# A gated cross-attention block with a mixture of experts: plain fp32 down products, and the routing weights multiplied in on VectorE

## What was changed

- `SPLIT` is an empty list, so all 36 downs are plain fp32. `ah` and `al` are no longer made, and `w_hi` and `w_lo` hold only the gate and the up weights (`WS` = 2).
- `scale(d)` stands in VectorE's queue instead of GpSimd's, in the same form.
- `act(i)` from slot 18 on waits for down i - 18 instead of its `al`.
- `LAG`, `AT`, `ROUTER_PACE`, `SCALE_AT` and `SCALE_AHEAD` have new numbers.

```
-LAG = [8, 8, 9, 8, 9, 8, 8, 7, 7, 7, 6, ...
+LAG = [9, 1, 9, 7, 10, 5, 3, 1, 7, 7, 2, ...
-    "keep_warm": [-31, -20, -20, -18, -16, -16, -10, -5, -5, -2],
+    "keep_warm": [-35, -12, -18, -16, -18, -20, -5, -6, -9, -4],
-ROUTER_PACE = [3, 4, 3, 5]
-WHOLE = range(34, SLOTS)
+ROUTER_PACE = [4, 3, 2, 4]
+SPLIT = []
-SCALE_AT, SCALE_AHEAD = 0, 4
+SCALE_AT, SCALE_AHEAD = 3, 1
+WS = 3 if SPLIT else 2
...
-        w_hi = sb("w_hi", [P, KB, 3, P], F32R)
-        w_lo = sb("w_lo", [P, KB, 3, P], F32R)
+        w_hi = sb("w_hi", [P, KB, WS, P], F32R)
+        w_lo = sb("w_lo", [P, KB, WS, P], F32R)
...
             def gate_up(i):
                 dve.wait_ge(sg_ready, i + 1)
                 dve.wait_ge(u_done, i + 1)
-                if i >= RING:
-                    dve.wait_ge(al_ready, i - RING + 1)
+                if i >= RING and i - RING in SPLIT:
+                    dve.wait_ge(al_ready, splits_before(i - RING) + 1)
+                elif i >= RING:
+                    dve.wait_ge(down_done, i - RING + 1)
...
+            def scale(d):
+                b, k = place(d)
+                if k == 0:
+                    return
+                for n, (k0, _) in enumerate(CB_CHUNKS):
+                    if k == k0:
+                        dve.wait_ge(cb_in[b % 2][n], 32 * (b // 2 + 1))
+                dve.wait_ge(act_ready, d + 1)
+                dve.tensor_tensor(act[:, d % RING], act[:, d % RING], cb[:, b % 2, k - 1], ALU.mult).then_inc(act_scaled, 1)
...
-                        if d not in WHOLE:
+                        if d in SPLIT:
                             split_act_lo(d)
+                for i in slot_at(t, SCALE_AT):
+                    ahead = max(DOWNS[min(i + SCALE_AHEAD, SLOTS)], default=-1) + 1
+                    for d in range(scaled, ahead):
+                        scale(d)
+                    scaled = max(scaled, ahead)
...
-                if d in WHOLE:
+                if d not in SPLIT:
                     if k:
                         pe.wait_ge(act_scaled, scaled_before(d))
```

More of the change, by code:

```diff
@@ L61 @@
 AT = {
-    "ctxT": [-68],
-    "keep_warm": [-31, -20, -20, -18, -16, -16, -10, -5, -5, -2],
[L65 to L105, removed]
-}
-ROUTER_PACE = [3, 4, 3, 5]
-WHOLE = range(34, SLOTS)
+    "ctxT": [-61],
+    "keep_warm": [-35, -12, -18, -16, -18, -20, -5, -6, -9, -4],
+    "small": [-43],
+    "small_dve": [-20],
+    "gk_lo": [-8],
+    "w_hi": [-11, -11, -5, -3, -1, 3, 5, 6, 12],
@@ new lines @@
+    "w_lo": [-11, -2, 2, 2, 3, 4, 11, 11, 16],
+    "stats1": [-46, -44, -28, -4, 28],
+    "rstd1": [-62, -60, -50, -9, 55],
+    "norm1_dve": [-41, -39],
+    "norm1": [None, None, -13, 10, 40],
+    "T1": [-47, -24, -15, 11, 48],
+    "xnT": [-54, -29, -6, 10, 51],
+    "h": [-39, -24, -10, 12, 58],
+    "square": [-31, -25, -1, 14, 55],
+    "z": [-22, -19, 0, 18, 55],
+    "tanh": [-26, -17, 0, 18, 63],
+    "a": [-20, -17, 4, 24, 62],
+    "attend": [-20, -17, 8, 31, 66],
+    "residual": [-17, -9, 11, 31, 64],
@@ new lines @@
+    "stats2": [-10, -9, 12, 33, 65],
+    "rstd2": [-14, -11, 9, 42, 68],
+    "norm2_dve": [-5, -3],
+    "norm2": [None, None, 16, 36, 75],
+    "T2": [-8, -5, 22, 41, 77],
+    "x_hi": [-5, -3, 23, 40, 77],
+    "x_lo": [-2, -2, 25, 43, 76],
+    "logits_pe": [2, 28, 59, 90],
+    "logits_dve": [0, 34, 55, 87],
+    "logits": [1, 32, 58, 91],
+    "router": [6, 37, 57, 88],
+    "combT_pe": [24, 57, 68, 109],
+    "combT": [23, 54, 81, 114],
+    "y": [64, 101, 120, 168, 184],
+    "yT": [66, 105, 125, 188, 194],
@@ L291, in scaled_before, with splits_before @@
             return sum(1 for n in range(d + 1) if place(n)[1])
+        def splits_before(d):
+            return sum(1 for n in SPLIT if n < d)
         def tokens(u):
@@ L405, in split_lo @@
                 pool.wait_ge(w_hi_ready, k + 1)
[L406 to L417, removed]
+                pool.tensor_tensor(w_lo[:, k], w_raw[:, k, 0:WS], w_hi[:, k].bitcast(F32), ALU.subtract).then_inc(w_lo_ready, 1)
             pool.wait_ge(const_ready, 3)
-            scaled = 0
             for t in range(FIRST, LAST):
@@ L430, in _ @@
                     split_lo(k)
[L431 to L435, removed]
         @block.scalar
@@ L450, in split_hi @@
                 act_e.wait_ge(w_in[c], 48 if c == 0 else 80)
-                act_e.activation(w_hi[:, k], w_raw[:, k], ACT.Copy).then_inc(w_hi_ready, 1)
+                act_e.activation(w_hi[:, k], w_raw[:, k, 0:WS], ACT.Copy).then_inc(w_hi_ready, 1)
             def small_inputs():
@@ L521, in split_act_hi @@
                     act_e.wait_ge(act_ready, d + 1)
-                if d >= 2:
-                    act_e.wait_ge(down_done, d - 1)
-                act_e.activation(ah[:, d % 2], act[:, d % RING], ACT.Copy).then_inc(ah_ready, 1)
+                n = splits_before(d)
+                if n >= 2:
+                    act_e.wait_ge(down_done, SPLIT[n - 2] + 1)
+                act_e.activation(ah[:, n % 2], act[:, d % RING], ACT.Copy).then_inc(ah_ready, 1)
             def evac_y(v):
@@ L722, in _ @@
             dve.wait_ge(sentinels, 2)
+            scaled = 0
             for t in range(FIRST, LAST):
@@ L856, in down @@
                 else:
-                    pe.wait_ge(al_ready, d + 1)
-                    three(bank_y[:], k, 2, ah[:, d % 2], al[:, d % 2], first, last).then_inc(down_done, 1)
+                    n = splits_before(d)
+                    pe.wait_ge(al_ready, n + 1)
+                    three(bank_y[:], k, 2, ah[:, n % 2], al[:, n % 2], first, last).then_inc(down_done, 1)
                 reader["y"] = (y_ready, b + 1)
```

10 lines of the change are left out of this document (6 added, 4 removed).

## What the kernel has to compute

```
x = x + tanh(g_xattn) * xattn(layernorm(x), ctx)
    # h = xn @ ctx.T (77 columns), a = gelu(h, tanh form), a @ ctx
x = x + tanh(g_ffn) * moe(layernorm(x))
    # scores = sigmoid(xn @ gate_kernel), + bias; 16 experts in 4 groups,
    # best 2 groups by the sum of their two best, best 4 experts among them,
    # weights normalised and times 2.5 -> combine[token, expert]
    # y = sum_e combine[:, e] * ((silu(xn @ w_gate[e]) * (xn @ w_up[e])) @ w_down[e])
    # + shared expert: (silu(xn @ sw_gate) * (xn @ sw_up)) @ sw_down
```

## Where the time went without the edit

| | |
|---|---|
| time, median of 2 runs | 133.67 us (133.48 to 133.85) |
| the profiled execution | 133.2 us |
| its span, first to last instruction | 131.5 us |
| mean granted TensorE clock | 0.96 of full |
| TensorE matmuls busy | 108.7 us (83%), 492 records |
| VectorE busy | 104.1 us (79%) |
| ScalarE busy | 69.7 us (53%) |
| GpSimd busy | 69.0 us (53%) |
| chain that ended last | TensorE 39%, VectorE 33%, DMA 11%, GpSimd 4% |

### Profiler output for the unedited kernel

The page is one execution under the profiler, slowest core; times in us unless marked ns, Lnnn a source line. Parts: engine busy times, 40 slices in busy tenths (PEclk is TensorE's granted clock), DMA queues, the critical chain, the costliest instruction groups (busy, mean ns, idle before and its releaser), DMA issues.

```text
span 131.5 us, 1848 instructions
## 1 busy us (share of the span) xinstructions
PE 108.7 (83%) x492; PEld 83.2 (63%) x492; DVE 104.1 (79%) x300; ACT 69.7 (53%) x141; POOL 69.0 (53%) x83
## 2 busy tenths in 40 slices
PE   4779969978995899960999999975869899797881
PEld 4639848845883668620778878754547688685630
DVE  0575776999999995999999865999997944984912
ACT  4159457859453688650374768443354717265320
POOL 2546799380016899994210593716355526709700
PEclk9975699999999999999589999999999999999999
DMA  3699600000059912795000024893000259740002
GB/s 95 148 230 275 163 2 0 5 0 0 12 155 229 224 35 92 226 216 118 0 0 0 0 90 134 223 222 64 2 0 2 90 188 199 210 126 0 0 0 80
DMA packets 12985, 12.68 MB, mean 96 GB/s; under 512 B 5627, under 2 KB 8111, under 8 KB 12975
## 3 DMA queue, kind: packets, MB, share of 16 engines
q1 hardware_dynamic: 12656, 12.41, 37.4%
q10 hardware_dynamic: 319, 0.16, 0.4%
HBM read 11.38 MB, written 1.18 MB: 96 GB/s over the span
## 4 chain that ended last, share of the span: by engine, by line
PE 39%; DVE 33%; DMA 11%; issue 5%; POOL 4%; SPq 3%; ACT 3%; DVEq 0%; ACTq 0%; POOLq 0%
DVE al L709 8%; DMA cb<-combine_weights 7%; DVE act L705 4%; PE bank_y L818 4%; POOL act L417 3%; SPq L346 3%; PE bank_g L818 3%; PE bank_y L820 3%; PE bank_y L819 3%; PE bank_g L819 3%; PE bank_g L820 3%; PE bank_u L820 3%; PE bank_u L818 2%; PE bank_u L819 2%; PE bank_h L794 2%
## 5 line engine op out<-in xcount | busy, mean ns | idle before, releaser
L417 POOL TENSOR_TENSOR act<-act,cb 128x512 f32<-128x512 f32 x32 | 44.5, 1410 | 34.7 <-DMA cb<-combine_weights 23.2
L709 DVE TENSOR_TENSOR al<-act,ah 128x512 fp32r<-128x512 f32 x34 | 31.2, 934 | 4.2 <-ACT ah L524 3.9
L524 ACT ACTIVATE ah<-act 128x512 fp32r<-128x512 f32 x34 | 21.1, 627 | 20.1 <-PE bank_y L820 15.7
L705 DVE TENSOR_TENSOR act<-sg,bank_u 128x512 f32<-128x512 f32 x36 | 24.4, 679 | 6.7 <-PE bank_u L820 3.7
L514 ACT ACTIVATE sg<-bank_g 128x512 f32<-128x512 f32 x36 | 21.3, 594 | 12.5 <-PE bank_g L820 12.0
L818 PE MATMUL bank_y<-ah,w_lo 128*128 128x512 f32 x34 | 15.4, 453 | 12.1 <-DVE al L709 12.1
L818 PEld LDWEIGHTS bank_y<-ah,w_lo 128*128 128x128 f32 x34 | 6.5, 192 | 18.1 <-DVE al L709 14.8
L818 PE MATMUL bank_g<-xh,w_lo 128*128 128x512 f32 (+1 forms) x37 | 15.8, 428 | 0.0
L820 PE MATMUL bank_g<-xl,w_hi 128*128 128x512 f32 (+1 forms) x37 | 14.6, 394 | 0.0
L819 PE MATMUL bank_g<-xh,w_hi 128*128 128x512 f32 (+1 forms) x37 | 14.6, 394 | 0.0
L818 PE MATMUL bank_u<-xh,w_lo 128*128 128x512 f32 (+1 forms) x37 | 14.4, 390 | 0.0
(11 more groups left out here) (102 smaller groups left out, 186.1 us busy)
## 6 DMA issues: line engine op xcount, KB each, us to landing
cb<-combine_weights SPq DMA_DIRECT2D x8, 512.0 KB, 8.1
cb<-combine_weights SPq DMA_DIRECT2D x16, 128.0 KB, 2.9
cb<-combine_weights SPq DMA_DIRECT2D x8, 256.0 KB, 4.1
xt<-in_x_dram SPq DMA_DIRECT2D x3, 256.0 KB, 3.9
out_dram<-ot SPq DMA_DIRECT2D x3, 256.0 KB, 2.0
w_raw<-in_L_ffn_w_gate_dram SPq DMA_DIRECT2D x4, 128.0 KB, 3.4
w_raw<-in_L_ffn_w_up_dram SPq DMA_DIRECT2D x4, 128.0 KB, 3.7
w_raw<-in_L_ffn_w_down_dram SPq DMA_DIRECT2D x2, 256.0 KB, 4.2
```

Source lines behind the costliest of these rows:

```text
L417: pool.tensor_tensor(act[:, d % RING], act[:, d % RING], cb[:, b % 2, k - 1], ALU.mult).then_inc(act_scaled, 1)
L524: act_e.activation(ah[:, d % 2], act[:, d % RING], ACT.Copy).then_inc(ah_ready, 1)
L705: dve.tensor_tensor(act[:, i % RING], sg[:, i % 3], bank_u[i % 2][:], ALU.mult).then_inc(act_ready, 1)
L709: dve.tensor_tensor(al[:, d % 2], act[:, d % RING], ah[:, d % 2].bitcast(F32), ALU.subtract).then_inc(al_ready, 1)
```

## Forecast, written ahead of the run

TensorE waiting for VectorE's `al` cost 12.1 us; afterwards TensorE bounds: slot 1 at 20.7, 91.9 work and 5.5 stalls end the loop at 118.1; the end, 1.7 around and 0.5 to the median give 124.4 us, range 120.5 to 130.0.

## On the chip

The edit saved 8.9% of the run time.

The changed kernel takes **121.27 us** (median of 11 runs, 119.57 to 123.21); the kernel before took 133.67 (131.28 to 137.38 over the 10 runs measured beside it). The ratio is 0.911, 95% interval 0.902 to 0.920: faster. Both kernels have fast and slow executions; a ratio with an interval is formed from the fast ones alone, a median holds all of them. The forecast was 124.4 us in a range of 120.5 to 130.0. The profiled execution took 119.71 us with a span of 118.0.

A forecast was written before the change was run, and what follows sets the result against it.

The forecast's parts named there:

- likeliest case: Whole kernel: 124.4 us, its own range 122 to 127, chance 45%.
- the rival of 14%: In the loop nothing stalls but the end: 1.4 us of stalls instead of 5.5, 120.3 us; chance 14%.
- Bound: In the loop TensorE becomes the bound, with 91.9 us of work; VectorE has some 82 us.
- Split removed: 34 down products made plain: VectorE loses 31.2 us of `al`, TensorE pays 5.6 us more, at 0.865 each.
- The rival of 0.93: Plain down products cost 0.93 us each instead of 0.865: 126.7 us; chance 10%.
- Scaling at 0.60: 32 scalings moved to VectorE's queue at 0.60 us each, 19.2 us in all.
- GpSimd holds VectorE up: Before the change, GpSimd's two-input scaling lengthens VectorE's operations: `al` from 659 to 1769 ns, router steps about 1 us.
- The wait for `cb`, 1.5 us: VectorE's scalings wait for `cb` to land, which costs the loop 0.5 to 3 us, taken as 1.5.
- The end, 1.4 us: Before the last seven downs TensorE waits for the last `act`, one scaling and semaphores: 1.4 us.
- Small gaps, 2.6 us: TensorE's small gaps in the loop shrink from 5.7 to 2.6 us, as fewer hang on VectorE.
- Start, 0.8 us: Fewer warm-ups before `attend(1)` bring slot 1 forward by 0.8 us, bounds 0 and 1.0.

The follow-up runs named there:

- e4: Changed kernel with the scaling put back on GpSimd, plain down products and new tables kept: 124.94 us.
- e10: Changed kernel's code with the tables of before, every third down product (4, 7, ... 31) split again, scalings one slot earlier: 121.82 us.
- e1: Kernel before with all down products plain and the scaling on VectorE, order tables of before: 120.70 us.
- e2: Kernel before with only the split removed; scaling stays on GpSimd, tables of before: 121.62 us.
- e9: The changed kernel measured once more, unaltered: 121.96 us, beside 135.57 for the kernel before.
- e6: Changed kernel plus an extra GpSimd product of two 128x512 tiles, read by nobody, in slots 3 to 34: 139.05 us, ratio to before 1.044.

## Review

### Why the prediction was right, and where it was off

The time (121.27 against 124.4) lies in the range, but below the likeliest case's own 122 to 127, and nearer to the rival of 14% (120.3 us, 1.4 us of stalls): the stalls were 2.9 us, not 5.5. By its steps:

- **Bound.** TensorE becomes the bound: held. Its work by the prediction's prices, 91.9 us, fills all but 2.9 us of the loop. But VectorE is close behind: with 13.8 us less work on TensorE the loop fell by 7.6 us only.
- **Split removed.** VectorE loses `al`, TensorE pays 0.865 a piece: held. The 14 records of the last burst take 6.28 us, and eight of them 3.44 to 3.59 us on the chain, so 0.43 to 0.45 a record. The rival of 0.93 did not come. The Trainium skill's "FP8 and Floating Point Precision" (section TensorE Precision Notes) states four passes for true FP32; at one sixth of a slot a pass, an estimate, that is this 0.93, and the trace has 0.86 to 0.87.
- **Scaling at 0.60.** Held: 0.60 apart, and VectorE at 84.4 us against some 82.
- **GpSimd holds VectorE up.** The mechanism was right, its weight was not. The prediction took it as the reason why `al` is late. Without it, TensorE still waits 6.4 us for `al`; with it but without the split, stalls are 3.8 us. The split itself, by its chain and its load on VectorE, weighed more.
- **The wait for `cb`, 1.5 us.** This step failed: no wait at all, in any of the four rounds. SyncE's write of `comb` and VectorE's scalings in round 0 of the changed kernel:

```profile
32.00 0.51 SPq L336 DMA_DIRECT2D combine_weights<-combT  x1
...
37.51 0.68 DVE L713 TENSOR_TENSOR act<-act,cb 128x512 f32<-128x512 f32 x1
...
41.72 1.29 DVE L713 TENSOR_TENSOR act<-act,cb 128x512 f32<-128x512 f32 x2
...
48.56 2.49 DVE L713 TENSOR_TENSOR act<-act,cb 128x512 f32<-128x512 f32 x4
```

The transpose of `comb` starts at 31.39. Chunk 0 was wanted 6.0 us behind it (`act(8)` ends at 37.38), chunk 2 with the second scaling of the second row at 10.9, chunk 3 with the second of the third row at 17.8; the prediction had 5.6, 10.4 and 16. So VectorE asks later than it thought. The landing times were less wrong: in e4, where GpSimd's waits show them, chunk 0 of round 0 came 5.3 us behind the write, as forecast, and chunk 3 14.7 instead of 15.9. For chunk 0 this leaves 0.1 us. That it never waited is partly luck, and in e10, with the scalings a slot earlier, VectorE did wait.
- **The end, 1.4 us.** Held to 0.04 us.
- **Small gaps, 2.6 us.** Mis-sized: 2.9 of stalls less 1.44 leave 1.5. The 2.6 had no row of its own; it was a guess at what would be left of 5.7.
- **Start, 0.8 us.** The profile shows 2.35 us, but the same kernel profiled again shows 21.46 - 20.60 = 0.86. What the tables give there lies under the spread of the start.

The three misses (`cb` 1.5, gaps 1.1, start 1.5) all made the forecast too long, so none hid another. They add up to 4.1 us, and 123.9 - 4.1 = 119.8 is the profiled time of 119.71. The median is 1.5 us above that; the second profile of this kernel, with the later start, took 121.16 us.

### What to carry to other kernels

Before a product is split to save TensorE a fifth of its time, count what its extra operands cost the engines that feed it: here 0.165 us saved on TensorE took 0.69 us of VectorE, 0.63 of ScalarE and a chain of four links, and plain products, which cost TensorE 5.6 us more in all, were worth 10 us. Price an operation's move by what it does to its neighbours, too: an operation of GpSimd on SBUF tiles added up to 1.1 of its own 1.3 us to VectorE's operations with two SBUF inputs, even those of 0.2 us, and left alone those that read a bank. When equal steps stand at an even pace, look at what each waited for before you call the pace their own price: it can be the feeder's. And take a profile of the same kernel twice before you explain a microsecond of its start.

### What was not expected

- **A granted clock of 1.00 does not mean full speed.** In the run with the old tables (e1) the ten warm-ups take 2.34 us under a granted clock of 1.00 all through the start, in e2 the same ten take 1.28 us. The record, then e1's granted clock in that window (the 1.00 behind the busy times), then e2's record:

```profile
11.67 2.34 PE L780 MATMUL bank_y<-ident 128*128 128x128 f32 x10
```

```profile
11.50:14.00 2.50, 2.50 (x14) 2.50 (x14) 1.72 (x7) 2.25 (x7) 1.22 (x3) 1.00 1.29 236
```

```profile
10.45 1.28 PE L780 MATMUL bank_y<-ident 128*128 128x128 f32 x10
```

2.34 is also the time in the kernel before, where the clock is given as 0.50. So in the start the durations tell the level, and the clock row does not. Slot 1 started at 19.0 to 23.1 us over the profiles, the same kernel at 19.11 and 20.60, and the half-downs run, with the same order of the start, at 23.08.

- **VectorE is next, and close.** It is busy for 84.4 us of 118.0, yet when the down products were halved, 6.2 of 13.8 us came back as stalls. A share of busy time over the whole span does not show this; in a burst of down products VectorE gives out a scaling every 0.60 us, and TensorE can't be faster than that.
- **One extra GpSimd product a slot, for nobody, costs 17.8 us,** while the real scaling on GpSimd in place of VectorE's costs 0.9 us with the old tables (e2 against e1) and 3.0 with the new ones (e4 against e9). In e6 VectorE has its own 20 us of scalings on top, to be held up in; that this is what counts was not tried.
